# Products u*B of ten tiles made with time on the partitions

## The edit

Ten tiles (`TURNED`) get their product u*B in another way. Once a quarter, TensorE turns u (time onto the partitions) into PSUM, and ScalarE copies it to `ut`; likewise the odd columns of B, once for each direction, into `bt`. For a turned tile ScalarE then multiplies each of the eight 128x128 chunks of `ut` by a column of `bt` as the scale, into `vt`; TensorE turns the chunks back into `bv`, where the scan reads them. `SHARED` loses tiles 7 and 51 and so has 12 tiles. `delta1` and `u1`, so far two pairs of halves each, become three halves each, with the first channel group's half common to both images in flight; `raw_dbc` moves into `yt`. The load of the weights starts one tile later (`W_AT`).

```diff
-    SHARED = (7, 11, 15, 19, 23, 27, 31, 35, 39, 43, 47, 55, 59, 63)
-    B_AHEAD, V_AHEAD = 5, 5
+    TURNED = (1, 5, 9, 13, 17, 33, 41, 45, 49, 57)
+    SHARED = (11, 15, 19, 23, 27, 31, 35, 39, 43, 47, 55, 59)
+    A_AHEAD, B_AHEAD, V_AHEAD = 2, 5, 5
...
+    TURN_B_AT = (38, 4)
+    TURN_U_AT = (54, 10, 27, 42)
+    W_AT, RAW_AT = 55, -6
...
-        delta1 = [sb(f"delta1_{s}", [P, DT, T]) for s in range(2)]
-        u1 = [sb(f"u1_{s}", [P, DT, T]) for s in range(2)]
+        delta1 = sb("delta1", [P, DT + 1, T])
+        u1 = sb("u1", [P, DT + 1, T])
...
 
-        def delta_of(d, s):
-            return delta1[s] if d else delta0
-
-        def u_of(d, s):
-            return u1[s] if d else u0
+        def place(d, s, c):
+
+            return (1 if c == 0 else 2 * s) if d else c
+
+        def delta_of(d, s, c):
+            return (delta1 if d else delta0)[:, place(d, s, c), :]
+
+        def u_of(d, s, c):
+            return (u1 if d else u0)[:, place(d, s, c), :]
+
+        def both_halves(pair, d, s):
+
+            return pair[:, s:s + DT, :] if d else pair[:]
+
+        def swapped(d, s):
+            return d == 1 and s == 0
 
         def parts_of(d, s):
...
+        vt = sb("vt", [P, T])
+        ut = sb("ut", [P, T])
+        bt0 = sb("bt0", [P, T // P, NS // 2])
+        bt1 = [sb(f"bt1_{s}", [P, T // P, NS // 2]) for s in range(2)]
+
+        def bt_of(d, s):
+            return bt1[s] if d else bt0
 
...
+            def scale_turned(it, k, s):
+
+                d, n = QUARTER_DIR[k // NS], k % NS
+                act.wait_ge(bt_out, it * DIRS + (2 - d))
+                act.wait_ge(ut_out, turns(it, k // NS))
+                if not (k == TURNED[0] and early(it, 1)):
+                    act.wait_ge(v_turned, turned_v(it, k))
+                for q in range(CHUNKS):
+                    scaled_one = nc.scalar.activation(vt[:, chunk(q)], ut[:, chunk(q)], ACT.Copy,
+                                                      scale=bt_of(d, s)[:, q, n // 2:n // 2 + 1])
+                scaled_one.then_inc(vt_ready, 1)
+
+            def copy_turned_u(it, quarter):
+                if not (quarter == 0 and early(it, 1)):
+                    act.wait_ge(vt_ready, turned_v(it, quarter * NS))
+                act.wait_ge(u_turned, turns(it, quarter))
+                nc.scalar.copy(ut[:], banks[:]).then_inc(ut_out, 1)
+
+            def copy_turned_b(it, d, s):
+                act.wait_ge(b_turned, it * DIRS + (2 - d))
+                nc.scalar.copy(bt_of(d, s)[:],
+                               bank[0][:, 0:CHUNKS * NS // 2].rearrange("p (q n) -> p q n", q=CHUNKS)
+                               ).then_inc(bt_out, 1)
+
+            def both_signs(h, i, at, to, bias, done):
+                nc.scalar.activation(at[:, half(h)], bank[i % 2][:], ACT.Abs, bias=bias).then_inc(abs_done, 1)
+                nc.scalar.activation(to[:, half(h)], bank[i % 2][:], ACT.Relu, bias=bias).then_inc(done, 1)
 
...
+                if k == TURN_B_AT[0]:
+                    copy_turned_b(n, 1, s)
+                if k == TURN_U_AT[0]:
+                    copy_turned_u(n, 0)
...
+                    if k + A_AHEAD in TURNED:
+                        scale_turned(it, k + A_AHEAD, s)
+                    if more and k + A_AHEAD - TILES in TURNED:
+                        scale_turned(it + 1, k + A_AHEAD - TILES, 1 - s)
+                    if k - AHEAD == TURN_B_AT[1]:
+                        copy_turned_b(it, 0, s)
+                    if k - AHEAD in TURN_U_AT[1:]:
+                        copy_turned_u(it, TURN_U_AT.index(k - AHEAD))
...
+            def turn_v(it, k, s):
+
+                pe.wait_ge(vt_ready, turned_v(it, k + 1))
+                pe.wait_ge(h_ready, tiles(it, k - 1))
+                for q in range(CHUNKS):
+                    mm = pe.transpose(bv[k % 2][:, chunk(q)], vt[:, chunk(q)], ident[:])
+                mm.then_inc(v_turned, 1)
+
+            def turn_u(it, quarter, s):
+                d = QUARTER_DIR[quarter]
+                pe.wait_ge(u_ready, it * 2 + (2 - d))
+                for q in range(CHUNKS):
+                    mm = pe.transpose(banks[:, chunk(q)], u_of(d, s, quarter // 2)[:, chunk(q)], ident[:])
+                mm.then_inc(u_turned, 1)
+
+            def turn_b(it, d):
+                for q in range(CHUNKS):
+                    mm = pe.matmul(bank[0][:, q * NS // 2:(q + 1) * NS // 2], dbc[:, chunk(q)], ident[:, 1:NS:2],
+                                   start=True, stop=True)
+                mm.then_inc(b_turned, 1)
...
+                if k == TURN_B_AT[0]:
+                    pe.wait_ge(dtp_out, n * (2 * FILLS) + FILLS)
+                    turn_b(n, 1)
+                if k == TURN_U_AT[0]:
+                    pe.wait_ge(dtp_out, n * (2 * FILLS) + 2 * FILLS)
+                    turn_u(n, 0, s)
...
+                    to_bv = turn_v if (k + 2) % TILES in TURNED else rep_b
                     if (k + 2) % TILES in SHARED:
                         pass
                     elif k + 2 < TILES:
-                        rep_b(it, k + 2, s)
+                        to_bv(it, k + 2, s)
                     elif more:
...
+                    if k == TURN_B_AT[1]:
+                        pe.wait_ge(ut_out, turns(it, 0))
+                        if more:
+                            pe.wait_ge(logvar, (it + 1) * NH + 1)
+                        turn_b(it, 0)
+                    if k == TURN_U_AT[1]:
+                        pe.wait_ge(bt_out, it * DIRS + 2)
+                        if more:
+                            pe.wait_ge(logvar, (it + 1) * NH + NH)
+                        if not early(it, 1):
+                            pe.wait_ge(gated, it * DT)
+                        turn_u(it, 1, s)
+                    if k == TURN_U_AT[2]:
+                        if not early(it, 1):
+                            pe.wait_ge(gated, it * DT)
+                        if more:
+                            pe.wait_ge(conv_out, (it + 1) * (2 * FILLS) + 2 * FILLS)
+                        turn_u(it, 2, s)
+                    if k == TURN_U_AT[3]:
+                        pe.wait_ge(gated, it * DT + 1)
+                        turn_u(it, 3, s)
                     weights(k - W_AT)
                     if more:
...
-                    dve.wait_ge(v_ready, own(it, k + 1))
+                    if k in TURNED:
+                        dve.wait_ge(v_turned, turned_v(it, k + 1))
+                    else:
+                        dve.wait_ge(v_ready, own(it, k + 1))
...
-                    if k + 1 not in SHARED:
+                    if k + 1 not in TURNED + SHARED:
```

More of the change, by code:

```diff
@@ L69, in conv_seq_kernel @@
     LOADX_AT = 54
-    W_AT, RAW_AT = 54, -6
+    TURN_B_AT = (38, 4)
+    TURN_U_AT = (54, 10, 27, 42)
+    W_AT, RAW_AT = 55, -6
     COPY_AT, BACK_AT, FINISH_AT, OUT_AT = (36, 4), (39, 7), (41, 9), (45, 11)
@@ L131, in conv_seq_kernel @@
         assert len(SHARED) % NV == 0
+        vt = sb("vt", [P, T])
[4 more added lines that the diff above has]
+            return bt1[s] if d else bt0
         yt = sb("yt", [P, T])
         raw_w = yt[:, 0:DT * D].rearrange("p (c d) -> p c d", c=DT)
-        raw_dbc = sb("raw_dbc", [P, D])
+        raw_dbc = yt[:, DT * D:DT * D + D]
         raw_dtp = sb("raw_dtp", [P, DT, P])
@@ L214, in conv_seq_kernel @@
         c_loaded = [sem(f"c_loaded{i}") for i in range(NC)]
+        b_turned = sem("b_turned")
+        bt_out = sem("bt_out")
+        u_turned = sem("u_turned")
+        ut_out = sem("ut_out")
+        vt_ready = sem("vt_ready")
+        v_turned = sem("v_turned")
         vb_loaded = [sem(f"vb_loaded{i}") for i in range(NV)]
@@ L222, in own, with turned_v, turns @@
         def own(it, k):
-            return it * (TILES - len(SHARED)) + (k - sum(t < k for t in SHARED))
+            return it * (TILES - len(TURNED) - len(SHARED)) + (k - sum(t < k for t in TURNED + SHARED))
         def others(it, k):
             return it * len(SHARED) + sum(t < k for t in SHARED)
+        def turned_v(it, k):
+            return it * len(TURNED) + sum(t < k for t in TURNED)
+        def turns(it, quarter):
+            return it * 4 + (quarter + 1)
         CYCLES = (10, 10, 11, 11, 11, 11)
@@ L405, in times_b @@
                 pool.wait_ge(vb_loaded[i % NV], it * (16 * len(SHARED) // NV) + 16 * (i // NV + 1))
-                nc.gpsimd.tensor_tensor(v, u_of(d, s)[:, c, :], v, ALU.mult).then_inc(vp_ready, 1)
+                nc.gpsimd.tensor_tensor(v, u_of(d, s, c), v, ALU.mult).then_inc(vp_ready, 1)
             def prepare(k, n, s):
@@ L419, in prepare @@
                     if k == DELTA_AT[j]:
-                        pool.dma_start(delta_of(d, s)[:], scratch[j][:], accum_op=ALU.add).then_inc(delta_ready[j], 16)
+                        pool.dma_start(both_halves((delta0, delta1)[d], d, s), scratch[j][:],
+                                       accum_op=ALU.add).then_inc(delta_ready[j], 16)
                     if k == U_AT[j]:
@@ L427, in prepare @@
```

(53 more changed lines are left out.)

## What the kernel has to compute

```python
def _ssm(x, dbc_w, dtp_w, dtp_b, A_log, Dp):
    A = -jnp.exp(A_log)
    dbc = jnp.einsum('bld,ed->ble', x, dbc_w)
    delta, Bm, Cm = jnp.split(dbc, [DT_RANK, DT_RANK + D_STATE], axis=-1)
    delta = jax.nn.softplus(jnp.einsum('blr,dr->bld', delta, dtp_w) + dtp_b)
    dA = jnp.exp(delta[..., None] * A)
    dBu = delta[..., None] * Bm[:, :, None, :] * x[..., None]
    # step over time: h = dA_t * h + dBu_t;  y = einsum('bdn,bn->bd', h, C_t)
    return y + x * Dp

# _block, per layer
xn = (x - mu) / jnp.sqrt(var + LN_EPS) * ln_g + ln_b
xp = xn @ pw.T + pb;  z = silu(xp)
xf = softplus(xp @ cfw.T + cfb);      x1 = _ssm(xf, ...)
xb = softplus(xp[:, ::-1] @ cbw.T + cbb);  x2 = _ssm(xb, ...)[:, ::-1]
return x1 * z + x2 * z + skip
```

## Where the time went without the edit

| | us | per pass (of 96) |
|---|---|---|
| profiled execution, its time | 19934.59 | |
| its span | 19932.9 | 207.6 |
| VectorE busy | 19455.5 (98%) | 202.7 |
| GpSimd busy | 19157.3 (96%) | 199.5 |
| TensorE busy (matmul) | 14528.1 (73%) | 151.3 |
| ScalarE busy | 11945.0 (60%) | 124.4 |

### Profiler output for the unedited kernel

One profiled execution on the slowest core, in us unless ns is written; L12 is line 12 of the kernel. 1 busy time (PEld: TensorE's weight loads), 2 busy tenths in 40 slices (PEclk: granted clock), 3 DMA queues, 4 the chain that ended last, 5 costly groups with the idle time before them and its releaser, 6 DMA issues.

```text
span 19932.9 us, 254164 instructions
## 1 busy us (share of the span) xinstructions
PE 14528.1 (73%) x76704; PEld 9891.2 (50%) x76704; DVE 19455.5 (98%) x11328; ACT 11945.0 (60%) x12793; POOL 19157.3 (96%) x8468
## 2 busy tenths in 40 slices
PE   7777777777777777777777777777777777777776
PEld 4454544445554454554545444445545454455454
DVE  7999999999999999999999999999999999999999
ACT  6565655656556565665656656565565656656564
POOL 7999999999999999999999999999999999999999
PEclk8999999999899899999999999999998999999998
DMA  6777777777777777777777777777777777777776
GB/s 213 229 235 228 232 233 228 234 229 236 227 230 236 225 235 233 226 235 230 236 228 234 233 225 236 228 233 232 228 236 224 235 234 228 234 229 235 230 235 215
DMA packets 1241817, 4594.63 MB, mean 231 GB/s; under 512 B 164480, under 2 KB 175232, under 8 KB 1191040
## 3 DMA queue, kind: packets, MB, share of 16 engines
q1 hardware_dynamic: 1106560, 4035.41, 59.3%
q0 software_dynamic: 82944, 503.35, 12.6%
q10 hardware_dynamic: 50688, 36.88, 0.7%
HBM read 4046.61 MB, written 134.22 MB: 210 GB/s over the span
## 4 chain that ended last, share of the span: by engine, by line
issue 46%; DVE 31%; PE 15%; ACT 5%; DVEq 1%; POOL 1%; ACTq 1%; DMA 0%; POOLq 0%
DVE tile L934 17%; DVE bv L918 11%; PE y L756 6%; PE bank L789 5%; PE bv L746 4%; ACT tile L562 2%; DVE w L949 1%; ACT pre L570 1%; ACT bv L562 1%; POOL tile L394 1%; ACT xf L567 1%; DVE z L941 1%; DVE yt L941 1%; PE bank L777 0%; DVEq L917 0%
## 5 line engine op out<-in xcount | busy, mean ns | idle before, releaser
L394 POOL TENSOR_TENSOR tile<-tile,c 128x1024 f32<-128x1024 f32 x6144 | 14669.4, 2486 | 670.1 <-DVE tile L934 572.4
L934 DVE TENSOR_TENSOR_SCAN tile<-tile,bv 128x1024 f32<-128x1024 f32 x4800 | 10775.0, 2275 | 138.7
L756 PEld LDWEIGHTS y<-ident,tile 128*128 128x128 f32 x49152 | 6530.2, 156 | 1125.5 <-issue 359.5
L756 PE MATMUL y<-ident,tile 128*128 128x128 f32 x49152 | 7068.6, 298 | 5.6 <-POOL tile L394 5.6
L746 PE MATMUL bv<-parts,select 128*128 128x512 bf16 x9600 | 3320.4, 432 | 5107.4 <-DVE tile L934 5092.9
L918 DVE TENSOR_TENSOR bv<-u,bv 128x1024 f32<-128x1024 f32 x4800 | 5720.0, 1214 | 118.9 <-PE bv L746 102.9
L562 ACT ACTIVATE tile<-delta,a_step 128x1024 f32<-128x1024 f32 x4800 | 5339.6, 1141 | 129.9 <-PE y L756 115.9
L746 PEld LDWEIGHTS bv<-parts,select 128*128 128x128 bf16 x9600 | 687.2, 104 | 7045.1 <-DVE tile L934 6808.2
L562 ACT ACTIVATE bv<-delta,a_step 128x1024 f32<-128x1024 f32 x1344 | 1504.4, 1119 | 3526.9 <-DVE tile L934 3354.2
L406 POOL TENSOR_TENSOR v<-u,v 128x1024 f32<-128x1024 f32 x1344 | 3347.3, 2491 | 0.0
L934 DVE TENSOR_TENSOR_SCAN tile<-bv,v 128x1024 f32<-128x1024 f32 x1344 | 3044.2, 2265 | 108.9 <-ACT bv L562 104.7
(11 more groups left out here) (74 smaller groups left out, 10264.3 us busy)
## 6 DMA issues: line engine op xcount, KB each, us to landing
c<-c_rows SPq DMA_DIRECT2D x6144, 512.0 KB, 4.7
v<-c_rows SPq DMA_DIRECT2D x1344, 512.0 KB, 5.9
w<-pre POOLq DMA_DIRECT2D x96, 1024.0 KB, 11.0
xf<-tmp POOLq DMA_DIRECT2D x96, 1024.0 KB, 11.8
delta<-pre POOLq DMA_DIRECT2D x96, 1024.0 KB, 10.7
delta<-tmp POOLq DMA_DIRECT2D x96, 1024.0 KB, 10.8
pre<-out_dram SPq DMA_DIRECT2D x88, 1024.0 KB, 6.8
out_dram<-z POOLq DMA_DIRECT2D x96, 512.0 KB, 9.1
```

What stands on the lines that cost most here:

```text
L394: nc.gpsimd.tensor_tensor(tile_of(k)[:], tile_of(k)[:], c_sb[k % NC][:], ALU.mult).then_inc(p_ready, 1)
L756: mm = pe.matmul(y[:, chunk(q)], tile_of(k)[:, chunk(q)], ident[:], is_transpose=True, start=(k % HALF_TILES == 0 and q % (CHUNKS // NH) = ...
L934: nc.vector.tensor_tensor_scan(h, a, b, 0.0, ALU.mult, ALU.add).then_inc(h_ready, 1)
```

## Forecast, written ahead of the run

The prediction took GpSimd, at 194.5 us a pass just above VectorE's 193.0 us, to bound the kernel; about 6 us of stall made 200.5 us a pass, about 19250 us in all, range 19020 to 19620 us.

## On the chip

The kernel now needs 1.1% more time.

The changed kernel takes 20171.57 us (median of 4 runs, 20143.4 to 20181.72); the kernel before took 19948.47 us beside it. The ratio is 1.0111, with a 95% interval from 1.0094 to 1.0129: slower by about 1.1%. The profiled execution has a span of 20141.7 us, 208.8 us more than before, or 209.8 us a pass instead of 207.6. Its mean granted clock of TensorE is 0.926, against 0.916 before, so a lower clock over the whole kernel is not what made it slower.

What follows compares the result with a forecast made beforehand.

Steps and rivals of the forecast that it cites:

- Work removed: Per pass, eight fewer products take 9.7 us off VectorE, leaving 193.0; two fewer take 5.0 us off GpSimd, leaving 194.5.
- the sum: The forecast time of a pass: GpSimd's 194.5 us plus about 6 us of stall, giving 200.5 us.
- 56 us of room: TensorE, busy 151.3 us of a 207.6 us pass, was claimed to hold the added turns in its 56 us left.
- 14 tiles a pass: TensorE's added turns as counted in the forecast: ten turned tiles, and u four times, in each pass.
- ScalarE's collisions: Where soft-plus logarithms, gate and a scale meet within four tiles: 1 to 2 us of stall at three or four places.
- GpSimd's queue of finished tiles hides part of it: Claim that tiles waiting at GpSimd cover part of the 1 to 2 us stalls ScalarE causes; no size for the part.
- The base of the sum: The forecast started from GpSimd's 194.5 us a pass, the longest engine by a little over VectorE's 193.0 us.
- 6 us of new stalls: The stall a pass added to GpSimd's 194.5 us, from ScalarE's added work at three or four places.
- the 197 us: The forecast's time for a pass with no loss in coupling between engines, some 197 us.
- 200.5 us: The forecast time of one pass, 194.5 us plus about 6 us, for a kernel of about 19250 us.
- The way to the slower side: Scales behind waits in ScalarE's queue delay exponentials at most turned tiles by over 1.3 us each: 20000 us; slower 0.09.

## Review

### Why the prediction was wrong

Predicted were 19250 us, 3.5% faster, in a range from 19020 to 19620 us; measured were 20171.57 us, 1.1% slower.

The main cause: the change takes 8.2 us a pass of work off VectorE and adds 10.4 us a pass of waiting, above all because the new turns on TensorE and the new scales on ScalarE are queued ahead of results that VectorE needs at once. Two such places, tiles 41 and 32, hold 6.2 of the 10.4 us. With the same ten turned tiles' work, but a shorter turn of the backward B, and tiles 21 and 53 turned in place of 33 and 13, the kernel took 19593.47 us, 578 us less, ratio 0.9822 (0.9805 to 0.9838). Another 2.3 us lie at tiles 14 to 16, where TensorE has idle times, 1.7 us a pass, for which the profile names nothing; their cause stays open.

- Work removed: right but for a little. Predicted were 193.0 us for VectorE and 194.5 us for GpSimd a pass; the profile has 194.5 and 195.4 us. Ten tiles' scales, predicted at 2.7 us each, took 2.43 us, and ScalarE is busy for 152.1 us a pass (predicted 156).
- The prediction left TensorE out of the sum, since its 56 us of room a pass should hold the turns. This is the step that failed. Its count of them, 14 tiles a pass, also left out the two turns of B, one of which stands ahead of tile 41. TensorE still is busy for only 77% of the span, but it takes its instructions in order, and room elsewhere in the pass doesn't help tile 41: the turn of B (3.58 us) and the turn of the product (1.95 us) follow a wait for ScalarE, and VectorE stands 3.80 us a pass. With no tile turned, but u and B still turned, the kernel took 20381.69 us, against 20027.48 us with neither of the two turns: 354 us for work that the sum priced at nothing. With only the backward turn of B made shorter (1.91 us in place of 3.58), the changed kernel took 19930.17 us, 241 us less.
- ScalarE's collisions: the mechanism was right at the gate, where scales, table loads and Silu meet (predicted 1 to 2 us, measured 2.44 us ahead of tile 32). Choosing tile 21 in place of 33 gave 271 us back. Three or four such places on ScalarE were forecast; only this one stands out. At tile 41, where another group of soft-plus logarithms follows a scale, the wait ended on TensorE; ScalarE has a part in it, since TensorE waited there for ScalarE's delta, 157.6 us in all against 28.7 us with no tile turned.
- "GpSimd's queue of finished tiles hides part of it": wrong. For 13 of the 15 even tiles from 22 to 50 the product with C begins, in the median, 2.4 to 2.9 us after its scan has begun, and a scan lasts 2.28 us: GpSimd is right behind VectorE and has no queue there. Its idle time ahead of these products rose from 7.0 to 13.2 us a pass, and VectorE's wait became a wait of both. Nor can a queue behind VectorE shorten VectorE's own time, which is its work and its waits added up.
- The base of the sum: 194.5 us of GpSimd plus 6 us of new stalls took for granted that VectorE's old waits would vanish; the 197 us that the prediction gave for a pass without loss in coupling was not what its sum started from. VectorE's own sum is work 194.5 + old idle time 4.9 + new waits 10.4 = 209.8 us. Of the 9.3 us by which 200.5 us was short, 4.4 us is new waits beyond the 6, and 4.9 us is the old idle time that was left out.
- The way to the slower side was named as ScalarE delaying most of the turned tiles' exponentials by 1.3 us each, with 20000 us. The time was near by luck, the place was not the one: exponentials came late about once a pass (218.0 us in all), and the larger part was TensorE's (457.6 us for the spread of B, 102.9 before, and 366.2 us for the turned products).

### What to carry to other kernels

Work moved onto an engine with room is priced by its place in that engine's queue, not by its busy share: list for each added block what stands behind it, when the bottleneck needs that, and how long the block is there, at the clock that the trace shows for that place. When two engines are balanced within 1%, as here with 194.5 and 195.4 us in a pass of 209.8, do not count on the one to hide the other's waits; start the sum from the bottleneck's busy time plus the idle time that it already has. Before choosing which tiles to move, look for those whose added work would follow a wait or a long block, such as the gate's table loads here; two tiles placed elsewhere and one shorter turn were worth 6 us a pass. Small moves count as well: with none of the turns, the weights' load, which then starts one tile later, landed after 11.5 us instead of 2.7, and TensorE stood waiting for it.

### What the runs showed of the hardware

Windows of the kernel after around tile 41: stretch, length, busy us (instructions) of PE, PEld, DVE, ACT, POOL, then the granted clock of TensorE, the DMA engines' busy share and GB/s.

```profile
10460.00:10468.00 8.00, 6.06 (x35) 3.89 (x34) 8.00 (x5) 3.57 (x6) 7.05 (x5) 1.00 0.78 300
10468.00:10474.00 6.00, 3.12 (x12) 1.59 (x11) 5.90 (x5) 5.72 (x12) 6.00 (x4) 0.90 0.51 182
10474.00:10480.00 6.00, 4.68 (x23) 4.28 (x22) 3.35 (x2) 5.17 (x8) 6.00 (x4) 0.50 0.78 252
10480.00:10484.00 4.00, 4.00 (x25) 4.00 (x24) 2.51 (x2) 2.94 (x3) 2.09 (x2) 0.62 0.62 217
10484.00:10490.00 6.00, 4.92 (x42) 4.34 (x40) 5.42 (x4) 5.38 (x11) 3.97 (x3) 1.00 0.62 152
```

From the timeline there:

```profile
10471.82 0.60 PE L830 MATMUL bv<-parts,select 128*128 128x512 bf16 x2 [2.49 <-DVE tile L1080]
```

In the stretch from 10474 us, in which B is turned, the granted clock is 0.50, the 1.2 GHz level. It had fallen at 10472.8 us, after TensorE had stood idle for 2.49 us until a scan of VectorE freed `bv` (10469.3 to 10471.8 us), and before its wait for ScalarE's delta began at 10474.8 us. The order was the same in all 82 of 95 passes in which the turn began at the lower level, so that last wait is not what made the turn slow. The turn of B took 3.58 us there in the median and 1.85 us at its other place in the pass; the eight transposes of the product took 1.95 us there and 1.04 to 1.09 us at most other turned tiles. So a block queued where the granted clock has fallen can cost twice its length: at tile 41, 3.58 + 1.95 = 5.53 us instead of 1.85 + 1.04 = 2.89 us. With no tile turned, where ScalarE reached that point without the scales, the same turn took 1.95 us in the median. With the turn of B made shorter it began at the lower level in 90 of 95 passes and took 1.97 us in the median; with tiles 21 and 53 turned in place of 33 and 13 as well, in 46 of 95, and it took 1.10 us. The Trainium skill, page "TensorE: Matmul & The Clock Gate", section "What's actually happening", says that the throttled state is the default and activity releases it; the trace agrees, with 0.50 in this stretch and 1.00 from 10484 us, when TensorE had worked on.

A product of an fp32 chunk with eight columns of the identity is recorded as two matrix instructions, a transpose of the same size as one: 16 records and 1.85 us against 8 records and 1.04 us at the 2.4 GHz level, although the product writes only 8 columns a chunk and the transpose 128. `LDWEIGHTS` shows the same two to one; whether the loads or the products set the time was not measured.
